# Softmax denominators in a gated cross-attention kernel: four products with ones on TensorE in place of GpSimd's partial sums

### What is the reference?

```python
x = x + tanh(g_xattn) * xattn(layernorm(x), ctx, ctx)     # q, k = ctx, v = ctx
x = x + tanh(g_ffn) * ffn(layernorm(x), ...)

def xattn(q, k, v):                # each (b, 256, 512); 8 heads of 32 rows
    qk = einsum('bdm,bdn->bmn', qh, kh) / sqrt(32)        # 512 x 512 per head
    sm = softmax(qk, axis=-1)
    return einsum('bmn,bcn->bcm', sm, vh)

def ffn(x):                        # router, top 6 of 8 gates, 6 routed experts
    w = softmax(x @ Wg + bg) * chosen
    routed = sum_e w_e * ((silu(x@Wgate_e + b) * (x@Wup_e + b)) @ Wdown_e + bdown_e)
    shared = silu(x @ Ws_up + bs_up) @ Ws_down + bs_down
    return routed + shared
```

### What was edited?

GpSimd's additions, their semaphore `pre_done` and the tile `presum` are gone. TensorE multiplies the ones with all four chunks of `probs` of each head and accumulates in `ps_d`. In the tail, each `den` piece stands right behind the `value` piece of its chunk and waits for the same exponentials as that. The slots of the tail (`TAIL`, and `LAST_TAIL` for the last group) are changed to match. The load into `sdn_raw` no longer waits for the last group's denominators.

```diff
-PRESUM = 1
-
-TAIL = (2, 0, 2, 5, 8, 10, 4, 7, 13, 14, 16, 18, 20, 21)
-LAST_TAIL = (1, 0, 5, 0, 2, 2, 5, 6, 7, 7, 9, 10, 10, 12)
+
+TAIL = (0, 1, 2, 3, 4, 5, 6, 7, 8, 10, 13, 14, 16, 18, 20, 21)
+LAST_TAIL = (0, 0, 1, 1, 2, 2, 3, 3, 5, 6, 7, 7, 9, 10, 10, 12)
...
-        return [("den", g, 0), ("value", g, 0), ("den", g, 1), ("value", g, 1), ("value", g, 2), ("value", g, 3)] + \
+        return [(kind, g, c) for c in range(NC) for kind in ("value", "den")] + \
             [(step, g) for step in ("sums", "denT", "denB", "resid", "stat2", "scale2", "norm2", "low2")]
...
-        for c in range(1, NC - 1):
-            slots[NC * h + LAG + c + PRESUM].append(("presum", h, c))
...
-        presum = sdn_raw
...
                 if e == 1:
-
-                    sp.wait_ge(pd_done, G)
                     sp.dma_start(sdn_raw[:], ...).then_inc(ld_sdn, 16)
...
-                elif kind == "presum":
-...
...
-                    g, part = piece[1:]
-                    if part == 0:
-                        pe.wait_ge(t_free, HG * (g + 1) * NC)
+                    g, c = piece[1:]
+                    pe.wait_ge(t_free, (HG * g + HG - 1) * NC + c + 1)
+                    if c == 0:
                         wait(pe, d_free, g)
-                    else:
-                        pe.wait_ge(pre_done, HG * (g + 1) * (NC - 2))
                     for j in range(HG):
-                        ins = mm(ps_d[HR * j:HR * j + HR, :], ones_v[:],
-                                 probs[:, g % 2, j, NC - 1, :] if part == 0 else presum[:, j, :],
-                                 start=part == 0, stop=part == 1)
-                    if part == 1:
+                        ins = mm(ps_d[HR * j:HR * j + HR, :], ones_v[:], probs[:, g % 2, j, c, :],
+                                 start=c == 0, stop=c == NC - 1)
+                    if c == NC - 1:
                         ins.then_inc(pd_done, 1)
```

More of the change, by code:

```diff
@@ L256, in build @@
         s_full, nm_rdy, lb_rdy = sem("s_full"), sem("nm_rdy"), sem("lb_rdy")
-        t_full, t_free, pre_done = sem("t_full"), sem("t_free"), sem("pre_done")
+        t_full, t_free = sem("t_full"), sem("t_free")
         m_full, m_free = sem("m_full"), [sem("m_free0"), sem("m_free1")]
@@ L441, in _ @@
                         gp.tensor_tensor(to[:, QL, :], normed(g)[:], to[:, QH, :].bitcast(F32), ALU.subtract).then_inc(q_rdy, 1)
-                elif kind == "presum":
[L444 to L451, removed]
-                    else:
-                        pool.wait_ge(pre_done, h * (NC - 2) + c - 1)
-                        gp.tensor_tensor(presum[:, j, :], presum[:, j, :], probs[:, g % 2, j, c, :], ALU.add)\
-                            .then_inc(pre_done, 1)
                 elif kind == "resid" and piece[1] < G - 1:
```

### What did one profiled run look like?

One profiled execution on the slowest core, in us unless ns is written; L12 is line 12 of the kernel. 1 busy time (PEld: TensorE's weight loads), 2 busy tenths in 40 slices (PEclk: granted clock), 3 DMA queues, 4 the chain that ended last, 5 costly groups with the idle time before them and its releaser, 6 DMA issues. The chain is left out here.

```text
span 248.6 us, 3119 instructions; the slowest of 8 cores (244.5 to 248.6 us)
## 1 busy us (share of the span) xinstructions
PE 219.7 (88%) x1070; PEld 151.5 (61%) x1070; DVE 135.1 (54%) x242; ACT 110.1 (44%) x192; POOL 136.5 (55%) x124
## 2 busy tenths in 40 slices
PE   0479589987999799697999899999999999999994
PEld 0335344335445353337777588888888888888883
DVE  3798396599967989264229808224412441244214
ACT  4657383567467756821166215323322343233100
POOL 5225384549565698840064876766476556664320
PEclk9999995999599889999999999999999999999999
DMA  6449735797680000426999200000000000000004
GB/s 146 129 174 215 206 7 191 193 300 267 160 167 0 0 3 0 158 95 181 281 297 343 89 0 0 3 0 0 0 3 0 0 0 0 3 0 0 0 3 169
DMA packets 20067, 23.48 MB, mean 94 GB/s; under 512 B 5628, under 2 KB 11772, under 8 KB 20052
## 3 DMA queue, kind: packets, MB, share of 16 engines
q1 hardware_dynamic: 20052, 23.29, 33.2%
HBM read 18.40 MB, written 4.19 MB: 91 GB/s over the span
## 5 line engine op out<-in xcount | busy, mean ns | idle before, releaser
L648 DVE TENSOR_REDUCE negmax<-ps_s 128x1 f32<-128x512 f32 x64 | 42.3, 684 | 14.0 <-PE ps_s L813 13.8
L813 PE MATMUL ps_s<-arena 96*128 96x512 f32 x64 | 37.1, 586 | 14.4 <-DMA arena<-arena 9.0
L468 POOL TENSOR_TENSOR arena<-probs,arena 128x512 fp32r<-128x512 f32 x30 | 38.7, 1291 | 17.2 <-ACT arena L570 17.2
L541 ACT ACTIVATE probs<-ps_t 128x512 f32<-128x512 f32 x64 | 37.0, 596 | 25.1 <-PE ps_t L834 24.8
L570 ACT ACTIVATE arena<-probs 128x512 fp32r<-128x512 f32 x30 | 19.0, 633 | 55.6 <-PE ps_s L773 21.8
L813 PEld LDWEIGHTS ps_s<-arena 96*128 96x128 f32 x64 | 15.4, 242 | 36.8 <-issue 19.0
L450 POOL TENSOR_TENSOR sdn_raw<-probs 128x512 f32<-128x512 f32 x16 | 20.3, 1270 | 26.5 <-ACT probs L541 16.7
L473 POOL TENSOR_TENSOR arena<-hv,arena 128x512 fp32r<-128x512 f32 x16 | 21.2, 1324 | 24.5 <-DVE arena L758 24.5
L834 PE MATMUL ps_t<-arena 98*128 98x512 f32 x64 | 30.5, 485 | 0.6 <-ACT probs L541 0.5
L771 PE MATMUL ps_t<-xt,arena 128*128 128x512 f32 (+1 forms) x64 | 23.5, 368 | 0.5 <-ACT hv L589 0.5
L771 PE MATMUL ps_s<-xt,arena 128*128 128x512 f32 (+1 forms) x64 | 23.4, 365 | 0.1
(11 more groups left out here) (154 smaller groups left out, 408.4 us busy)
## 6 DMA issues: line engine op xcount, KB each, us to landing
arena<-scratch SPq DMA_DIRECT2D x18, 256.0 KB, 5.8
scratch<-arena SPq DMA_DIRECT2D x12, 256.0 KB, 2.4
probs<-in_L_ffn_Wgate SPq DMA_DIRECT2D x5, 512.0 KB, 10.0
probs<-in_L_ffn_Wup SPq DMA_DIRECT2D x5, 512.0 KB, 10.7
probs<-in_L_ffn_Wdown SPq DMA_DIRECT2D x5, 512.0 KB, 11.6
xa<-in_x SPq DMA_DIRECT2D x4, 256.0 KB, 6.7
ct<-in_ctx SPq DMA_DIRECT2D x4, 256.0 KB, 6.6
sup_raw<-in_L_ffn_Ws_up SPq DMA_DIRECT2D x1, 1024.0 KB, 9.6
```

The costliest lines, as they stand in the source:

```text
L468: gp.tensor_tensor(shaped(w_slot(u)[:, 1, :], src), src, shaped(w_slot(u)[:, 0, :], src).bitcast(F32), ALU.subtract).then_inc(wlo_rdy, 1)
L541: nc.scalar.activation(probs[:, g % 2, h % HG, c, :], ps_t[c % 2][:], ACT.Exp).then_inc(t_free, 1)
L648: v.tensor_reduce(negmax[:, h % 2, c:c + 1], ps_s[c % 2][:], axis=AX.X, op=ALU.max, negate=True)\
L813: mm(ps_s[c % 2][:], qst[g % 2][0:STACK, j, c * P:(c + 1) * P], kst[g % 2][0:STACK, j, :], start=True, stop=True).then_inc(s_full, 1)
```

### What were the times without the change?

| what | value |
|---|---|
| time, median of 3 | 249.59 us (249.0 to 249.95) |
| span of the profiled execution | 248.6 us (cores: 244.5 to 248.6) |
| TensorE (PE) busy | 219.7 us, 88% |
| VectorE (DVE) busy | 135.1 us, 54% |
| ScalarE (ACT) busy | 110.1 us, 44% |
| GpSimd (POOL) busy | 136.5 us, 55% |
| first additions of two `probs` chunks (L450) | 16, mean 1270 ns |
| second additions (L454) | 16, mean 1309 ns |
| value products (L846) | 128 instructions, 19.4 us busy |

### What was predicted before the run?

The prediction saw no single engine holding the kernel throughout from about 28 to 114 us, with VectorE and TensorE full in turn. Its terms, 5.8 + 1 - 2 + 1.7 = 6.5 us, gave 256.0 us, range 252.0 to 259.5 us.

### Faster or slower?

The edit cost 3.2% of the run time.

The changed kernel takes 257.62 us (255.12 to 258.79) against 249.34 us for the kernel before in the same runs. The ratio is 1.032, with a 95% interval of 1.025 to 1.039: slower, and inside the forecast range of 252.0 to 259.5 us. Disturbed runs are left out of all ratios in this document.

What follows compares the result with a forecast made beforehand.

Steps and rivals of the forecast that it cites:

- my sum: Whole kernel: 5.8 + 1 - 2 + 1.7 = 6.5 us slower, giving 256.0 us.
- this relief buys next to nothing: From about 28 to 114 us: taking 32 additions of about 1.3 us off GpSimd gains almost no time.
- two value products leave slots in which they had filled waits: TensorE's waits for shifts (5.5 us) and maxima (1.8 us): the reason no more than 2 us was given back.
- 5.8 us for groups 0 to 2: Groups 0 to 2, where TensorE is already full: two added denominator chunks per group, three times 1.92 us.
- 1 us for the lower clock: Groups 0 to 2: the part of the added denominator products run at the lower clock adds about 1 us.
- 2 us back from waits: TensorE's waits for shifts (5.5 us) and maxima (1.8 us): 2 us of the added time given back.
- 1.7 us in the last group: Last group: four value and four denominator chunks take 7.8 us, ending at 113.4 against 111.69 us, 1.7 us more.
- my 0.96: One denominator chunk of eight instructions on TensorE costs 0.96 us at the full clock, about 1.9 us at the lower.

### Why was the prediction right in its number and wrong in its reasons?

**The main cause.** The changed kernel took 257.6 us against 249.3 us because it places its products badly and has more of them, and the gain from GpSimd's relief doesn't make up for that. Three runs give the parts. The kernel before without its additions, with no product more and in its own order, takes 244.9 us: the relief is worth 5.2 us beside its own runs of the kernel before (250.1 us). The changed kernel with all eight added chunks (a chunk is the eight instructions that multiply the ones with one chunk of the four heads), but in groups 0 to 2 with the order of before (the four denominator chunks of a group back to back, the value products in their old slots), takes 250.0 us: the added work costs 5.1 us. The changed kernel has that same work in its own order: 257.6 us, another 7.6 us. So -4.4 + 5.1 + 7.6 = 8.3 us from the medians (249.3, 244.9, 250.0, 257.6). The order is the largest part: with the order of before this change would have been worth nothing either way (ratio 1.001).

Most of those 7.6 us show in the steps from one group's first value product to the next group's, compared at the same clock. Between groups 1 and 2 the order costs 1.7 us (21.8 against 20.1), between groups 2 and 3 it costs 2.1 us (21.1 against 19.0), and behind the last group's first value product nothing. From group 0 to group 1, on cores where a transposed score product takes 0.63 us up to about 42 us and 0.40 us from then on, it costs 2.3 to 2.5 us (25.4 against 22.9 and 23.1). That is 6.1 to 6.3 us in all. What is left appears beside cores with a lower clock, and no run here isolates it.

**Right: the direction and the range. The size came out by luck.** I forecast 256.0 us, and it was 257.6. But I gave the relief nothing where it was worth 4.4 to 5.2 us, and the placement nothing where it cost 7.6 us; with the added work 1.4 us below my sum, the errors come to 1.8 us (8.3 against 6.5).

**Wrong: "this relief buys next to nothing".** I read it from two things: TensorE's waits named GpSimd nowhere, and the last addition was over well before its product ran. Both hold, and neither bears on it. GpSimd was hindering VectorE, one engine further back. VectorE casts the four maxima of each head and subtracts the cast from them, and TensorE's shift product waits for the result. The cast of 128x4 values from SBUF took 0.17 us alone and 1.22 us when an addition had begun 0.09 us before it, ending 0.03 us behind the addition. The subtraction behind it, with two operands in SBUF, took 1.18 us beside the next addition. TensorE then waited 1.34 us for the shift. The trace of before held the clue: operations on four columns with means of 516 and 608 ns, beside 684 ns for a reduction of 512 columns. With the additions running but waited for by no product, the kernel took 249.6 us, that of before, and TensorE waited 5.4 us for the shifts; with none, it took 244.9 us, with 1.7 us of these waits. That separates the blocking from the wait for the sums.

The Trainium skill says in "SBUF — State Buffer", section "Who interferes with whom", that VectorE and GpSimd share a pair of SBUF ports, held as an exclusive lock: a VectorE instruction with two SBUF inputs contends with a GpSimd instruction that reads SBUF, a cast can contend when its operands allow a mode that uses both ports, and a `tensor_reduce` on trn2 never does. This case's traces agree: the subtraction stretched from 0.17 to 1.18 us, the cast from 0.17 to 1.22 us, and the reductions, which read PSUM, stayed at 684 to 686 ns. Which mode the cast ran in, no trace here shows.

**Wrong by leaving it out: the placement.** I counted chunks and gave no price to where they stand; my only words on it were that two value products leave slots in which they had filled waits. At the full clock the changed kernel takes 21.8 us from the first value product of group 1 to that of group 2, and 20.1 us with the order of before; the next such step takes 21.1 and 19.0 us. Part of it is the breaks, places where a product of another shape follows. Single denominator chunks among the scores, with the value products where they had been, gave 21.4 and 20.3 us; the same four back to back gave 20.1 and 19.0 us. That is 1.3 us for three breaks less, an estimate of some 0.4 us for each (the transposes of the denominators also stand one slot earlier). The other part, 0.4 and 0.8 us, comes from moving the value products as well; I have not separated what in it are breaks, what are waits, and what comes of the transposes, which stand two slots later. In the last group, where no scores stand between the products, both orders took 8.9 us.

The Trainium skill's "TensorEngine Tiling (Array Packing)", section "Key Properties", says that a change of tiling mode drains TensorE. The value and denominator products use groups of 32 output partitions and the scores don't. The measured 0.4 us for each break agrees with such a cost, but no run here isolates the drain from other costs of a break.

**Too large in sum: the added work.** I had 5.8 us for groups 0 to 2, 1 us for the lower clock, 2 us back from waits, and 1.7 us in the last group, 6.5 us in all. With the denominators back to back the eight chunks cost 5.1 us together. Among scores, as in the changed kernel, a chunk costs 1.2 us rather than my 0.96: with two chunks of four left out in the changed order, the step of group 1 took 19.4 us instead of 21.8. And nothing came back from TensorE's waits through filling them. Without the additions its waits for the shifts are short (1.4 to 1.8 us in three or four waits) whether the products are added or not, and its waits for the maxima are 1.9 us in the changed kernel against 1.8 before.

**Right: the last group.** I gave its tail, from its first value product to the transposes of its denominators, 1.7 us more. At the full clock it grew by 2.0 us, from 6.9 to 8.9, and fell by 1.7 us when two chunks were taken out of it. That run's time did not fall (ratio 1.033), as the clock was low in this tail on its two slowest cores.

**About right in size, in another place: the clock.** I put 1 us on the lower clock, for the added products of groups 0 to 2. The slowest cores of the two profiled executions span 256.8 and 248.6 us, 8.2 us apart. Steps at the same clock, as above, give 7.7 of them: 2.9 us from group 0 to group 1 (25.4 against 22.5), 1.4 us in each of the next two, and 2.0 us in the last tail. Against these steps a fallen clock costs the slowest core of the changed kernel 1.1 us in group 2 (22.3 against 21.1) and 2.8 us in the last tail (11.7 against 8.9), and that of the kernel before 2.8 us, in groups 0 to 2. So the changed kernel loses some 1.1 us more to it, mostly in the last tail, and its slowest core began its first value product 0.6 us earlier. These are two profiled executions and no more. What made the clock fall in the last tail on one core and not on another, both after 1.8 to 2.6 us of TensorE work in 3 us, is open.

### What carries over to other kernels?

A GpSimd operation can cost time though nobody waits for it: look for VectorE operations that are much longer than their size asks for, and at what GpSimd does at that moment. When work moves onto TensorE, put the products of one shape back to back where other products would stand between them; beside the 244.9 us without them, the same eight chunks cost 5.1 us in a block, and 12.7 us spread among the scores, with the value products moved too and more of it at the lower clock. And when two changes come in one (here an engine relieved and an order changed), run each alone, as the sum of two errors can look like a good forecast.

### What did the runs show of the hardware that I had not expected?

- A VectorE operation on 128x4 values in SBUF takes 0.17 us, and up to 1.2 us when it begins after a GpSimd addition of 128x512 did: it ends with the addition. A cast that began 0.02 us ahead of an addition kept its 0.17 us (both in the kernel before). A reduction out of PSUM beside the same additions keeps its 684 ns.
- Eight column-group products cost 0.86 us behind others of their kind (the first two chunks of the last tail start at 105.02 and 105.87), about 1.2 us when they stand alone among scores of full width (two such chunks more lengthen a step from 19.4 to 21.8 us).
- A granted clock of 1.00 does not always mean full speed in the records: on one core of the kernel before, transposed score products took 0.63 us or more from 28 to 42 us with 1.00 recorded, as long as another core's where 0.50 was recorded, and 0.40 us from 42 to 56 us.
